# An image loaded as two transfers of two rows in place of four of one row, with DVE's first operations reordered

### What is the reference?

```python
def _L0_tok_ref(x):                     # x: (16, 3, 256, 256) f32
    kx, ky = _sobel_kernels()           # 3x3
    Ix = _dwconv(x, kx)
    Iy = _dwconv(x, ky)
    G = jnp.hypot(Ix, Iy)
    return jnp.sum(G, axis=1)           # (16, 256, 256)
...
h = _L0_tok_ref(x)
h = jnp.concatenate([jnp.broadcast_to(cls_tok, ...), h], axis=1)
h = h + _L0_attn_ref(_layernorm(h), ...)
h = h + _L0_ffn_ref(_layernorm(h), ...)
```

### Which lines change?

The four transfers of one slot become two of two adjacent slots, with one semaphore each; whoever waits for slot k now waits for its pair. On DVE, `edge_row(2)` moves behind `back_taps(0)` and `forward_taps(0)`, which read slots 0 and 1. TensorE waits for both pairs ahead of its first stencil.

```diff
-        img_row = [sem("img_row_%d" % r) for r in range(ROWS)]; img_tail = sem("img_tail")
+        img_two = [sem("img_two_%d" % k) for k in range(2)]; img_tail = sem("img_tail")
...
-            for r in (0, 2, 1, 3):
-                sp.dma_start(img[:, r:r + 1], x[:, r:r + 1]).then_inc(img_row[r], 16)
+            for k in range(2):
+                sp.dma_start(img[:, 2 * k:2 * k + 2], x[:, 2 * k:2 * k + 2]).then_inc(img_two[k], 16)
...
                 for k in rows:
-                    dve.wait_ge(img_row[k] if k < ROWS else img_tail, IMG_IN)
+                    dve.wait_ge(img_two[k // 2] if k < ROWS else img_tail, IMG_IN)
...
             edge_row(0)
-            edge_row(2)
             back_taps(0)
             forward_taps(0)
+            edge_row(2)
             back_below(0)
             edge_row(3)
...
             pe.wait_ge(negated, 6)
-            for r in (0, 2, 1):
-                pe.wait_ge(img_row[r], IMG_IN)
+            for k in range(2):
+                pe.wait_ge(img_two[k], IMG_IN)
             gy_stencil(0)
-            pe.wait_ge(img_row[3], IMG_IN)
             gy_stencil(1)
```

### Where does the old version spend its time?

The page is one execution under the profiler, slowest core; times in us unless marked ns, Lnnn a source line. Parts: engine busy times, 40 slices in busy tenths (PEclk is TensorE's granted clock), DMA queues, the critical chain, the costliest instruction groups (busy, mean ns, idle before and its releaser), DMA issues.

```text
span 176.2 us, 1967 instructions; the slowest of 8 cores (174.0 to 176.2 us)
## 1 busy us (share of the span) xinstructions
PE 145.2 (82%) x640; PEld 101.2 (57%) x640; DVE 141.7 (80%) x295; ACT 107.3 (61%) x195; POOL 5.4 (3%) x9
## 2 busy tenths in 40 slices
PE   0079999999999996999629889996689699987980
PEld 0045565556554563564427569975568388866780
DVE  0388899999999999999998987579458718798572
ACT  2300799499977888995942954464527516972560
POOL 0000000000000000000000200000000000170000
PEclk9999999999999999999966999999999969999997
DMA  5998991000000000000000000000000000000004
GB/s 129 222 314 152 337 322 24 0 2 4 0 0 2 0 0 0 0 4 0 0 2 0 0 0 4 0 0 0 0 4 4 0 0 0 0 0 0 4 0 120
DMA packets 4062, 7.25 MB, mean 41 GB/s; under 512 B 850, under 2 KB 2516, under 8 KB 4052
## 3 DMA queue, kind: packets, MB, share of 16 engines
q1 hardware_dynamic: 3748, 6.80, 14.0%
q10 hardware_dynamic: 304, 0.33, 0.7%
HBM read 6.60 MB, written 0.53 MB: 40 GB/s over the span
## 4 chain that ended last, share of the span: by engine, by line
PE 53%; DVE 29%; issue 5%; ACT 5%; DMA 5%; SPq 0%; DVEq 0%
PE psum L1341 20%; PE psum L1356 11%; DVE arena L414 8%; PE psum L1621 6%; DMA img<-x 5%; DVE arena L411 3%; PE psum L1654 2%; PE psum L1499 2%; DVE red L557 2%; DVE token L722 2%; PE psum L1575 1%; DVE arena L778 1%; DVE red L563 1%; PE psum L1519 1%; PE psum L1411 1%
## 5 line engine op out<-in xcount | busy, mean ns | idle before, releaser
L411 DVE TENSOR_TENSOR arena<-arena 128x768 f32<-128x768 f32 (+2 forms) x33 | 25.6, 798 | 0.7 <-ACT arena L1004 0.6
L1341 PE MATMUL psum<-img,cst 128*128 128x512 f32 (+1 forms) x32 | 13.1, 535 | 10.0 <-DMA img<-x 10.0
L1356 PE MATMUL psum<-arena,nident 128*128 128x512 f32 (+1 forms) x48 | 18.4, 498 | 1.2 <-DVE arena L414 1.2
L414 DVE SCALAR_TENSOR_TENSOR arena<-arena 128x768 f32<-128x768 int16 (+8 forms) x25 | 19.1, 792 | 0.3 <-ACT arena L1017 0.3
L1621 PE MATMUL psum<-arena,w1q 128*128 128x257 f32 x64 | 15.7, 410 | 0.4 <-DVE arena L763 0.4
L1341 PEld LDWEIGHTS psum<-img,cst 128*128 128x128 f32 x32 | 6.4, 206 | 14.8 <-issue 14.4
L1621 PEld LDWEIGHTS psum<-arena,w1q 128*128 128x128 f32 x64 | 13.2, 207 | 2.8 <-issue 0.6
L414 DVE SCALAR_TENSOR_TENSOR arena<-img 128x768 f32<-128x768 f32 x8 | 7.6, 955 | 8.5 <-DMA img<-x 7.9
L414 DVE SCALAR_TENSOR_TENSOR arena<-psum,cw,arena 128x512 f32<-128x512 f32 x13 | 9.8, 751 | 5.6 <-ACT arena L1169 4.7
L1356 PEld LDWEIGHTS psum<-arena,nident 128*128 128x128 f32 x48 | 8.2, 189 | 8.0 <-issue 4.3
L1356 PE MATMUL psum<-arena,cst 128*128 128x512 f32 (+1 forms) x32 | 12.0, 488 | 0.3 <-ACT square_r L1043 0.3
(11 more groups left out here) (229 smaller groups left out, 332.8 us busy)
## 6 DMA issues: line engine op xcount, KB each, us to landing
stage<-w SPq DMA_DIRECT2D x2, 1024.0 KB, 18.4
img<-x SPq DMA_DIRECT2D x4, 387.0 KB, 7.6
img<-x SPq DMA_DIRECT2D x1, 774.0 KB, 11.1
win<-w_in SPq DMA_DIRECT2D x1, 768.0 KB, 19.6
cst<-const SPq DMA_DIRECT2D x1, 715.5 KB, 12.5
wout<-w_out SPq DMA_DIRECT2D x1, 256.0 KB, 12.5
out<-out SPq DMA_DIRECT2D x2, 128.0 KB
out<-out ACTq DMA_DIRECT2D x2, 128.0 KB
```

Of the source, the lines that this page charges most:

```text
L411: return v.tensor_tensor(o, a, b, op)
L414: return v.scalar_tensor_tensor(out=o, in0=a, scalar=s, in1=b, op0=op0, op1=op1)
L1341: ins = mm(dst, weight[:, :], src[:, a:b, :], start=start, stop=stop)
L1356: ins = mm(dst, weight[:, :], src[:, first - a:last - a, :], start=start, stop=stop, skip_group_check=more)
```

### How long did it take before?

| | |
|---|---|
| time, median of 3 runs | 178.58 us (178.43 to 178.59) |
| the profiled execution | 178.01 us, span 176.2 us on its slowest core (174.0 to 176.2) |
| PE busy (TensorE matmul) | 145.2 us, 82% |
| DVE busy | 141.7 us, 80% |
| ACT busy (ScalarE) | 107.3 us, 61% |
| chain that ended last, by engine | PE 53%, DVE 29%, issue 5%, ACT 5%, DMA 5% |
| image slots, issue to landing | 387 KB x4: median 7.6 us; 774 KB x1: 11.1 us |

### Did it help?

New time over old: 1.0106, so slower.

The changed kernel takes 180.13 us (median of 4 runs, 179.64 to 180.40) against 178.50 us for the kernel before in the same comparison: ratio 1.0106, 95% interval 1.0082 to 1.0129. At 178.5 us that is 1.9 us more, from 1.5 to 2.3; the two medians differ by 1.6 us. The profiled execution took 179.64 us, with a span of 177.9 us on its slowest core, core 6; before it was core 0 with 176.2 us. The busy times are the same within half a microsecond: PE 145.7 us, DVE 141.7, ACT 107.3.

What follows compares the result with a forecast made beforehand. It took the kernel to be bound by the image's arrival, then TensorE: 178.58 us plus 1.7 for TensorE's later start is 180.3, less a few tenths for quicker transfers, giving 180.1 us, range 179.2 to 180.9.

Steps and rivals of the forecast that it cites:

- TensorE's start moves the end almost one for one: TensorE's chain of waits runs without a gap from 10.01 to 52.55 us, so a later first stencil delays the end equally.
- The first pair lands when its bytes had landed before, at about 8.1 us: Image load: rows 0 and 1 together are as many bytes as rows 0 and 2 were, landing at about 8.1 us.
- a few tenths: Image load: DMA engines already 93% and 96% busy in two microseconds, so larger transfers gain a few tenths of a us at most.
- DVE's two ops ahead of edge row 2 set its start, at 10.75 us: DVE: edge row 0 from 8.1 us, then back_taps and forward_taps at 0.87 us each; edge row 2 runs 10.75 to 11.7.
- that landing at about 10.5 us: Image load: rows 2 and 3 land at about 10.5 us, estimated from 774 KB at some 300 GB/s.
- 1.7 us later: TensorE's first stencil starts at about 11.7 us in place of 10.01, once edge row 2 is done.
- DVE catches up, but not the path: DVE's back_below still starts near 11.6 us, but edge row 4 and the first maximum wait for the first stencil and shift.

### Why was the prediction right?

The main cause: in the changed kernel row 2 lands only with the second pair, so the second input of TensorE's first stencil is late, and the whole rest of the kernel hangs on that stencil. TensorE's first matmul moved from 9.03 to 11.43 us in the mean of the cores, and from 10.01 to 12.00 us from slowest core to slowest core; the time rose by 1.06%. With the pairs alone and DVE's old order, the time still rose by 1.00%. With two transfers of the same size, but rows 0 and 2 paired first and TensorE waiting for that pair alone, it did not rise (ratio 0.9997). Part of that last result is TensorE's shorter wait, which brought 0.4% on its own: against single rows with the same waits, pairing rows 0 and 2 costs 0.4%, and pairing rows 0 and 1 costs 1.4% (1.0100 / 0.9959).

- **TensorE's start moves the end almost one for one.** Right. With nothing changed but a wait that held the first stencil back for a row it doesn't read, TensorE started 0.5 us earlier in the mean of the cores and the time fell by 0.41%, 0.7 us. Over six kernels with starts from 7.6 to 12.5 us, the span less the start stayed at 165.1 to 166.7 us on every core.
- **The first pair lands when its bytes had landed before, at about 8.1 us.** Right for the core that was read (8.07 us on the slowest core after), and in the mean of the cores 7.29 us against 7.22 us for the second single row. The larger transfers were expected to bring a few tenths; they brought nothing that can be seen at this landing. The Trainium skill, page "DMA: Bandwidth & Descriptors", section "Measured (HBM→SBUF, 128 partitions, SWDGE, issued from GpSimd)", advises to batch transfers to 1 MiB or more for throughput. A reader who went by that alone might expect a gain; these transfers are issued by the sync queue and stay below 1 MiB even when merged (774 KB), so no run here tests the rule itself. The same page says, under "Why a DMA increments its semaphore by 16 and not by 1", that only the full count means that all data has landed. The traces fit this: DVE's first op, which needs row 0 alone but waits for the pair's full count, started at 7.29 us in the mean of the cores, against 5.03 us when row 0 had a transfer of its own.
- **DVE's two ops ahead of edge row 2 set its start, at 10.75 us.** This step failed: on five of the eight cores it is the second pair's landing that sets the start of edge row 2. The size was near (10.89 us on the slowest core), but the releaser there was the second pair, landed at 10.87 us, and on four other cores DVE idled for it by 0.35 to 1.04 us. On the remaining three the four ops took 3.56 to 3.66 us in one piece, with hardly a wait. The forecast had that landing at about 10.5 us, just ahead of the op, and so took it off the path. With the two ops moved back behind edge row 2 the ratio was 1.0100 in place of 1.0106, so their place gives nothing back while the pairs stand. With four transfers of one row, issued as rows 0, 1, 2, 3, and DVE's new order, the time rose by 0.45%; how much of that is DVE's order, and how much the later transfer of row 2, no run shows. In the changed kernel the two delays run beside each other; they don't add up.
- **1.7 us later.** A little low. One core's trace was read, the slowest of before, and its rows had landed late that time (start 10.01 us against a mean of 9.03). In the mean of the cores the start moved by 2.40 us and the span by 2.03 us; the ratio gives 1.9 us, with an interval of 1.5 to 2.3. That the forecast of 180.1 us met the median of 180.13 us so closely is in part luck: between the slowest cores the start moved by 2.0 us in place of 1.7, the chain behind it was 0.3 us shorter, and the few tenths taken off for quicker transfers did not come.
- **DVE catches up, but not the path.** Right: on the slowest core its subtraction behind the four ops starts at 11.77 us (11.61 before), and it then waits 2.08 us in place of 0.55 for the first stencil. The first maximum moves from 19.03 to 20.71 us.

### What carries over to other kernels?

At the head of a kernel ask of each transfer which operation waits for it and what else rides along: a merged transfer lands with its last row, and whoever needs its first row pays. If rows are merged, merge those that the first consumer needs together, and let each consumer wait only for what it reads; here the one needless wait was worth 0.4%, pairing the wrong rows cost 1%, and pairing the right ones still cost 0.4% against single rows with the same waits. When two changes delay the same operation side by side, undoing one can show nothing, as putting DVE's order back did here (1.0100 in place of 1.0106): try each of them alone as well.

### What did the runs show of the hardware that was not expected?

The same transfers land at very different times on the cores of one execution: before, row 0 released DVE at 4.10 us on core 5 and at 6.32 us on core 6. A landing read from one core of this kernel is good to a microsecond or so.

TensorE's first stencil does the same work in very different times too. In the 48 core traces ScalarE could take it 6.9 to 8.6 us behind the first matmul, with no trend in how late that was. The timelines of TensorE in the changed kernel, on core 0 and on core 1, show where it goes (start us, us, operation):

```profile
10.64 2.90 PE L1341 MATMUL psum<-img,cst 128*128 128x512 f32 x4 [10.64 <-DVE arena L414]
13.33 1.51 PE L1341 MATMUL psum<-arena,nident 128*128 128x512 f32 x4
14.68 1.45 PE L1341 MATMUL psum<-arena,cst 128*128 128x512 f32 x4
```

```profile
12.00 2.90 PE L1341 MATMUL psum<-img,cst 128*128 128x512 f32 x4 [12.00 <-DVE arena L414]
14.69 2.77 PE L1341 MATMUL psum<-arena,nident 128*128 128x512 f32 x4
17.25 1.79 PE L1341 MATMUL psum<-arena,cst 128*128 128x512 f32 x4
```

The first group of four takes 2.90 us, later ones 1.45 us. On core 0 the second group is already quick, on core 1 only the third nearly so, for 1.5 us between the two cores. The granted clock reads 1.00, the upper of its two levels (2.4 GHz), over both stretches, so the rows don't tell why.

A slow first stencil doesn't decide how single spans scatter. In the 25 traces in which ScalarE could take it after 7.9 us or more, the span less the start is 165.1 to 165.7 us; in the 13 in which it could by 7.3 us, 165.6 to 165.9. The long ones, 166.2 to 166.7 us, are the ten in between (7.4 to 7.8 us), and they are also the ten in which the granted clock falls to 0.50 (1.2 GHz) for some 3 us between 139 and 145 us; in the other 38 it reads 1.00 there. The kernel before has both kinds: cores 2 and 4 run the same matmuls up to that point (26 in a row, a wait of 1.0 us, ten short ones), then the clock of core 2 falls from about 140.5 to 143.5 us and that of core 4 doesn't. ScalarE's next operation starts 3.87 us after the one before it on core 2 and 2.30 us on core 4. So this fall of the clock costs about 1.6 us; why only some cores have it, the rows don't tell.
